# Masking the first rows' diagonals on TensorE, idle products in their waits, and another order in the drain

### What is the reference?

```python
def attn(x, Wq, bq, Wk, bk, Wv, bv, Wo, bo, gamma, beta):
    q, k, v = split_heads(x @ Wq + bq), split_heads(x @ Wk + bk), split_heads(x @ Wv + bv)
    att = einsum('bhtd,bhsd->bhts', q, k) / sqrt(16)
    att = softmax(where(tril(ones((T, T))), att, -inf))
    o = einsum('bhts,bhsd->bhtd', att, v)            # heads joined: B, T, 256
    y = o @ Wo + bo
    return (y - mean(y)) * rsqrt(var(y) + 1e-5) * gamma + beta

def ffn(x, k0, k1, k2, s0, s1, s2):                  # k: booleans, w = where(k, 1, -1)
    h = concatenate([x, -x], -1)
    h = relu(s0 * h @ w0) * 2                        # 512 -> 1024
    h = relu(s1 * h @ w1) * 2                        # 1024 -> 1024
    return s2 * h @ w2                               # 1024 -> 256

x = x + attn(layernorm(x), ...)                      # x: 16 x 512 x 256
x = x + ffn(layernorm(x), ...)
```

### What does the change do?

- In rows 0 to 2 (FILL = 3) TensorE first writes a mask (0 or -32768 times 32768) into the diagonal units' banks and the scores are accumulated on it; VectorE reduces the bank directly. ScalarE's copy and POOL's mask of these units go. From row 3 on the diagonals are as before.
- In iterations 0 and 1, and in iteration 2 before step 62, TensorE has after most units two products of 512 columns into psV that nothing reads (idle_work).
- The FFN weights' expansion on POOL stands at the end of iteration -1 instead of its start; the difference of the first layer's weights on VectorE stands in iteration 1, step 20, instead of at the end of iteration -1.
- In iteration 0, row 1's x is transposed at steps 13 and 17 instead of 2 and 5, and its q and k made at steps 26, 38, 51 and 64 instead of 11, 18, 24 and 31. In iterations 1 and 2 q and k are read out earlier after their product.
- In the drain, the last two rows have further banks (psA for the transposed z, psV for the second half of the output, psB beside psC for the last row's layers), and in the iterations past the last row's attention the third layer of the row before stands ahead of the last row's first layer, with the last row's projection and norms 16 steps later.

```diff
+    MASK = 2.0 ** 15
+    FILL = 3
+    IDLE_WORK = 2
...
+        LAST_MIX = "3" * 16 + "1" * 16
...
+        def xt_steps(i):
+            return (13, 17) if isinstance(i, int) and i == 0 else X_AT
+        def qk_steps(i):
+            return (26, 38, 51, 64) if isinstance(i, int) and i == 0 else QK_AT
...
+        def late(i):
+            return isinstance(i, int) and i > B
+        def z_steps(i):
+            return (73, 74) if late(i) else Z_AT
+        def own_step(i, step):
+            return step - 16 if late(i) else step
+        def finish_steps(i):
+            return (MIX_AT + 8, MIX_AT + 16) if late(i) else FINISH_AT
+        def mix(i):
+            return LAST_MIX if late(i) else MIX
...
+        def last(c):
+            return isinstance(c, int) and c == B - 1
+        def c_bank(c, w):
+            return (psC if w % 4 < 2 or not last(c) else psB)[:, w % 2, :]
+        def out_bank(c, half):
+            return psV[:, :] if isinstance(c, int) and c >= B - 2 and half else psC[:, 2, :]
+        def z_bank(c, k):
+            return psA[:, k, :] if isinstance(c, int) and c >= B - 2 else psC[:, 2, :]
...
+            pool.affine_select(out=mask_unit[:, :], in_=mask_unit[:, :], compare_op=ALU.not_equal, fill=MASK, base=0,
+                               pattern=[[-1, P]], channel_multiplier=1)
+            pool.affine_select(out=mask[:, :, :], in_=mask[:, :, :], compare_op=ALU.is_ge, fill=-MASK, base=0,
+                               pattern=[[0, NT], [-1, P]], channel_multiplier=1).then_inc(s_mask, 1)
...
                     rstd(ln1, 0)
-                    ffn_weights()
...
+                    if not looped and i == -1 and step == STEPS - 1:
+                        ffn_weights()
                     for u in range(NS):
                         if step == UNIT_AT[u]:
-                            if a is not None and u % 5 in (0, 2):
+                            if a is not None and past(a, FILL - 1) and u % 5 in (0, 2):
                                 diagonal(a, heads(u // 5, u % 5 // 2))
...
+            def masked_max(a, u):
+                dve.wait_ge(s_s, NS * a + u + 1)
+                dve.tensor_reduce(rm_diag[:, :, heads(u // 5, u % 5 // 2), :],
+                                  score_bank(a, u)[:, :, :].rearrange("p e (n t) -> p e n t", n=NT), AX.X,
+                                  ALU.max).then_inc(s_dm, 1)
...
-                            if step == QK_AT[j] + (2 if past(i, 2) else 5):
+                            if step == qk_steps(i)[j] + (2 if past(i) else 5):
                                 qk_low(an, j)
...
-                    if not looped and i == -1 and step == 95:
+                    if not looped and i == 1 and step == 20:
                         w0_difference()
...
+                    masked = not past(a, FILL - 1)
+                    if masked:
+                        if u == 0 and not past(a):
+                            pe.wait_ge(s_mask, 1)
+                        for e in range(2):
+                            pe.matmul(score_bank(a, u)[:, e, :], mask_unit[:, :],
+                                      mask[:, :, :].rearrange("p n t -> p (n t)"), start=True, stop=False)
...
+                late_row = isinstance(c, int) and c >= B - 2
+                if late_row and t == 0:
+                    pe.wait_ge(s_cl, 2 * KF * c + KF + 2 * q + 2)
...
+            def idle_work(i, step):
+                if i:
+                    pe.wait_ge(s_mT, i)
+                    pe.wait_ge(s_o, NG * (i - 1) + sum(t < step for t in PV_AT))
+                if i == 2 and step > PROJECT_AT[1]:
+                    pe.wait_ge(s_y, 2)
+                for n in range(IDLE_WORK):
+                    pe.matmul(psV[:, :], identh[:, :], mask[:, :, :].rearrange("p n t -> p (n t)"), start=True, stop=True)
...
+                            if not looped and (0 <= i < 2 or i == 2 and step < MIX_AT) and step not in PV_AT and not (
+                                    i == 2 and PROJECT_AT[0] <= step < PROJECT_AT[1] + 6):
+                                idle_work(i, step)
```

More of the change, by code:

```diff
@@ L78, in layer_kernel @@
         vv = [sb(f"vv{n}", [P, NT, H * W + 15], f32) for n in range(2)]
+        mask_unit = sb("mask_unit", [P, P], f16)
+        mask = sb("mask", [P, NT, P], f16)
         diag = [sb(f"diag{n}", [P, 2, NT, P], f32) for n in range(2)]
@@ L152, in layer_kernel @@
         s_s = sem("scores_in_psum")
+        s_mask = sem("mask_ready")
         s_off = sem("max_off_diagonal")
@@ L253, in piece_at, with ends @@
             if step < L2_AT:
-                layer = MIX[step - MIX_AT]
-                return layer == "1", int(layer), MIX[:step - MIX_AT].count(layer)
+                layer = mix(i)[step - MIX_AT]
+                return layer == "1", int(layer), mix(i)[:step - MIX_AT].count(layer)
             return True, 2, step - L2_AT
-        def ends(step):
-            first, layer, f = piece_at(step)
+        def ends(i, step):
+            first, layer, f = piece_at(i, step)
             if layer == 1 and f % KC == KC - 1:
@@ L407, in iteration @@
                                 pack(b, 1 - par, g)
-                    if cr is not None and step == FINISH_AT[0] + 1:
+                    if cr is not None and step == finish_steps(i)[0] + 1:
                         store(cr, 1 - par, 0)
@@ L414, in iteration @@
                         shift(a, par)
-                    if cr is not None and step == FINISH_AT[1] + 1:
+                    if cr is not None and step == finish_steps(i)[1] + 1:
                         store(cr, 1 - par, 1)
@@ L461, in diagonal @@
             def diagonal(a, p):
-                pool.wait_ge(s_dc, HP * a + p + 1)
+                pool.wait_ge(s_dc, HP * (a - FILL) + p + 1)
                 pool.sem_inc(s_seen, 1)
@@ L471, in iteration @@
                     rstd(ln1, 0)
-                    ffn_weights()
                 for step in range(STEPS):
-                    if c is not None and step == Y_STATS_AT[-1] + 1:
+                    if c is not None and own_step(i, step) == Y_STATS_AT[-1] + 1:
                         rstd(lny, c)
-                    if c is not None and step == Z_NORM_AT[0] - 2:
+                    if c is not None and own_step(i, step) == Z_NORM_AT[0] - 2:
                         rstd(ln2, c)
@@ L537, in diagonal @@
                 act.wait_ge(s_s, NS * a + u + 1)
-                if past(a) or p > 1:
+                if past(a, FILL) or p > 1:
                     act.wait_ge(s_dm, HP * a + p - 1)
@@ L559, in z_high @@
                 act.wait_ge(s_z, 2 * c + k + 1)
-                act.activation(zT[0][:, k, :], z_bank(), ACT.Copy).then_inc(s_zh, 1)
+                act.activation(zT[0][:, k, :], z_bank(c, k), ACT.Copy).then_inc(s_zh, 1)
             def ffn_high(c, w):
@@ L564, in ffn_high @@
                 h = (h1 if w < KF else h2)[0]
-                act.activation(h[:, w % KF, :], c_bank(w), ACT.Relu).then_inc(s_ch, 1)
+                act.activation(h[:, w % KF, :], c_bank(c, w), ACT.Relu).then_inc(s_ch, 1)
             def iteration(i, par, looped=False):
@@ L571, in iteration @@
                 for step in range(STEPS):
-                    first, w = ends(step - 1)
+                    first, w = ends(i, step - 1)
                     row = c if first else cr
@@ L586, in iteration @@
                     for k in range(KC):
-                        if c is not None and step == Z_AT[k] + 1:
+                        if c is not None and step == z_steps(i)[k] + 1:
                             z_high(c, k)
-                        if an is not None and step == X_AT[k] + 1:
+                        if an is not None and step == xt_steps(i)[k] + 1:
                             x_high(an, k)
                     for j in range(4):
-                        if an is not None and step == QK_AT[j] + (1 if past(i, 2) else 3):
+                        if an is not None and step == qk_steps(i)[j] + (1 if past(i) else 3):
                             qk_high(an, j)
@@ L867, in iteration @@
                                 off_max(a, u)
-                    first, w = ends(step - 2)
+                            if step == UNIT_AT[u] + 1 and u % 5 in (0, 2) and not past(a, FILL - 1):
+                                masked_max(a, u)
+                    first, w = ends(i, step - 2)
                     row = c if first else cr
@@ L873, in iteration @@
                         for u in range(NS):
-                            if step == UNIT_AT[u] + 5 and u % 5 in (0, 2):
+                            if step == UNIT_AT[u] + 5 and u % 5 in (0, 2) and past(a, FILL - 1):
                                 diag_max(a, heads(u // 5, u % 5 // 2))
@@ L878, in iteration @@
                     for k in range(KC):
-                        if an is not None and step == X_AT[k] + 2:
+                        if an is not None and step == xt_steps(i)[k] + 2:
                             x_low(an, k)
```

(92 more changed lines are left out.)

23 lines of the change are left out of this document (10 added, 13 removed).

### What did one profiled run look like?

The page is one execution under the profiler, slowest core; times in us unless marked ns, Lnnn a source line. Parts: engine busy times, 40 slices in busy tenths (PEclk is TensorE's granted clock), DMA queues, the critical chain, the costliest instruction groups (busy, mean ns, idle before and its releaser), DMA issues. The chain is left out here.

```text
span 1439.9 us, 27800 instructions
## 1 busy us (share of the span) xinstructions
PE 1299.4 (90%) x9810; PEld 642.7 (45%) x9810; DVE 941.4 (65%) x1813; ACT 757.6 (53%) x980; POOL 438.5 (30%) x708
## 2 busy tenths in 40 slices
PE   4565769999999999999999999999999999989898
PEld 2222324454545445454545445454545444444454
DVE  6856476867676676767576776767576775744351
ACT  2346465655656565656645565656646564635121
POOL 3224242324242332323232333323232332313100
PEclk9777779999999999999999999999999999999999
DMA  6201203030312203040312213030302112020200
GB/s 187 74 17 53 85 24 114 17 136 16 102 43 83 73 34 111 20 135 16 112 33 86 69 43 102 24 131 16 115 31 86 52 59 72 24 69 24 67 15 15
DMA packets 70372, 93.04 MB, mean 65 GB/s; under 512 B 11244, under 2 KB 41548, under 8 KB 70220
## 3 DMA queue, kind: packets, MB, share of 16 engines
q1 hardware_dynamic: 70220, 91.09, 19.3%
HBM read 36.97 MB, written 25.69 MB: 44 GB/s over the span
## 5 line engine op out<-in xcount | busy, mean ns | idle before, releaser
L532 ACT ACTIVATE probs<-psB,exp_scale 128x1024 f32<-128x1024 f32 x320 | 356.1, 1113 | 259.5 <-PE psB L1074 258.6
L1153 PE MATMUL psC<-h1h,w 128*128 128x512 f16 x1024 | 391.4, 382 | 5.7 <-issue 5.7
L1153 PE MATMUL psC<-h1l,w 128*128 128x512 f16 x1024 | 389.1, 380 | 0.0
L457 POOL TENSOR_SCALAR_AFFINE_SELECT probs<-probs 128x256 f32<-128x256 f32 (+1 forms) x448 | 195.7, 450 | 375.9 <-ACT probs L532 375.4
L465 POOL TENSOR_SCALAR_AFFINE_SELECT diag<-diag 128x1024 f32<-128x1024 f32 x128 | 140.3, 1096 | 400.0 <-ACT diag L540 400.0
L540 ACT ACTIVATE diag<-psA 128x1024 f32<-128x1024 f32 x118 | 120.9, 1024 | 118.5 <-PE psA L1010 118.0
L1094 PE MATMUL psV<-probs,vv 128*32 128x512 f32 (+3 forms) x2048 | 159.1, 453 | 5.2 <-POOL probs L457 5.2
L1153 PEld LDWEIGHTS psC<-h1h,w 128*128 128x128 f16 x1024 | 100.1, 98 | 141.7 <-issue 54.4
L796 DVE TENSOR_REDUCE rm_diag<-diag 128x8 f32<-128x1024 f32 x128 | 154.6, 1208 | 1.6 <-POOL diag L465 1.2
L1010 PE MATMUL psA<-kS,qS 64*128 64x128 f16 (+2 forms) x1648 | 118.6, 247 | 35.6 <-DVE rm_off L787 28.6
L843 DVE SCALAR_TENSOR_TENSOR h1l<-psC,h1h 128x512 f16<-128x512 f32 x128 | 86.7, 687 | 94.2 <-ACT h1h L565 93.5
(11 more groups left out here) (177 smaller groups left out, 1786.5 us busy)
## 6 DMA issues: line engine op xcount, KB each, us to landing
outs<-osum SPq DMA_DIRECT2D x64, 256.0 KB, 2.2
x_in<-in_L_attn_x SPq DMA_DIRECT2D x16, 512.0 KB, 6.0
qS<-qkh SPq DMA_DIRECT2D x32, 256.0 KB
kS<-qkh SPq DMA_DIRECT2D x32, 256.0 KB, 2.9
att<-outs SPq DMA_DIRECT2D x32, 256.0 KB
rsum<-recips SPq DMA_DIRECT2D x32, 256.0 KB
x<-in_L_attn_x SPq DMA_DIRECT2D x16, 512.0 KB, 6.9
out<-x SPq DMA_DIRECT2D x32, 256.0 KB, 2.2
```

What stands on the lines that cost most here:

```text
L457: last = pool.affine_select(out=d, in_=d, compare_op=ALU.is_ge, fill=0.0, base=0, pattern=[[0, d.shape[1]], [1, P]], channel_multiplier=-1)
L532: act.activation(probs[:, slot(par, u), :, :], psB[:, :, :], ACT.Exp, scale=exp_scale[:, 0:1]).then_inc(s_exp, 1)
L1153: last = pe.matmul(c_bank(m), w1[:, k, m * P:(m + 1) * P], h1[part][:, k, :], start=(k == 0 and part == 0), stop=(k == KF - 1 and part == 1))
```

### How long did it take before?

| | before |
|---|---|
| median of 3 runs | 1449.5 us (1446.92 to 1450.89) |
| the profiled execution's own time | 1441.66 us |
| span of that execution | 1439.9 us, mean granted clock 0.96 |
| TensorE (PE) busy | 1299.4 us, 90% |
| VectorE (DVE) busy | 941.4 us, 65% |
| ScalarE (ACT) busy | 757.6 us, 53% |
| POOL busy | 438.5 us, 30% |
| diagonal copy on ScalarE, mean of one | 1024 ns |
| diagonal mask on POOL, mean of one | 1096 ns |
| diagonal maximum on VectorE, mean of one | 1208 ns |

### Faster or slower?

The kernel now needs 3.0% less time.

| | before | changed |
|---|---|---|
| median | 1449.97 us (1446.92 to 1450.89, 4 runs) | 1407.08 us (1397.38 to 1412.26, 4 runs) |
| ratio | | 0.9698, 95% interval 0.9665 to 0.9731 |
| the profiled execution's own time / its span | 1441.66 / 1439.9 us | 1397.38 / 1395.7 us |
| mean granted clock | 0.96 | 0.991 |
| TensorE (PE) busy | 1299.4 us | 1305.5 us |

The forecast was 1415 us with a range of 1401 to 1432 us. In five further runs beside the experiments the changed kernel took 1406.93 us, 0.9716 of before (0.9695 to 0.9737).

A forecast was written before the change was run, and what follows sets the result against it. The prediction took the head to be bound by a chain of waits between TensorE, ScalarE and VectorE, stretched by a low clock. Its terms, 8 + 11 + 8 + 8 = 35 us less, gave 1415 us, range 1401 to 1432.

The forecast's parts named there:

- 8, 11 and 8 us for rows 0, 1 and 2: Head: predicted savings of 8 us in row 0, 11 us in row 1 and 8 us in row 2.
- In row 0 VectorE stays the limit with the same reductions: Row 0: VectorE, busy 30.30 of 36 us, remains the limit; 8 us less from the transposes' wait and weight difference.
- The 4.56 us in which row 1's transposes stopped TensorE, and the weight difference, leave row 0: Row 0: TensorE's 4.56 us stop ends and the weight difference leaves VectorE, together 8 us less.
- A full clock takes 2 us from each of four PV groups: Row 1: full clock takes some 2 us from each of four PV groups, part of row 1's 11 us.
- The way to slower: Head: idle products don't lift the clock; some 45 pairs cost 40 us against 25 won, 1465 us; chance of slower 0.05.
- The drain: 8 us: Drain: second-layer products fill the 6.33 us reciprocal wait, new banks remove 0.76 us, shorter gaps elsewhere: 8 us less.
- Rows 3 to 13 unchanged: Middle of the kernel: rows 3 to 13 were forecast to stay unchanged.

The follow-up runs named there:

- the start's old order: Changed kernel with weights' expansion, weight difference, row 1's x, q and k, and q/k read-outs of rows 1 and 2 at old places: 1421.76 us, 0.9796 of before.

### Why was the prediction right in sign and range, and which terms were off?

The kernel went from 1449.97 to 1407.08 us, 43 us less, where 35 were forecast (1415 us, 1401 to 1432). The main cause is that TensorE no longer waits for other engines at the two ends of the kernel: between the profiled executions 27.8 us come from rows 0 to 2 and 14.2 us from the drain (24.4 to 27.8 and 13.0 to 15.1, if every profile with the same code in that part is taken). In the head most comes from two parts, against 1406.9 us for the changed kernel beside them. With the diagonals masked on POOL again and the weights' expansion at its old place the kernel took 1421.3 us; with the start's old order 1421.8. In the drain it is the order: with that alone put back the kernel took 1420.8 us.

- **8, 11 and 8 us for rows 0, 1 and 2.** The ends of these rows moved so that they gave 11.2, 11.6 and 5.0 us. The total, 27 against 27.8, was right, but in part by luck: the mask's share in row 0 was left out, and the clock's share was put too high (both below).
- **In row 0 VectorE stays the limit with the same reductions, so row 0's sum has nothing for the mask.** This step failed. Before, VectorE was busy 37.53 of 45.30 us in row 0, so it had waits; with the mask back on POOL, and the weights' expansion ahead of it as in the kernel before, row 0 itself was 5.0 us longer. Only after the change is VectorE nearly full there, 32.64 of 35.70 us.
- **The 4.56 us in which row 1's transposes stopped TensorE, and the weight difference, leave row 0.** Right: with the old order the wait was back with 4.59 us and row 0 ended 9.5 us later, some 1.6 of them scatter ahead of row 0. What lay behind the wait was not told: a piece of row 1's norm stands on POOL behind the weights' expansion, and could begin only when that ended, at 38.54 us instead of 35.01.
- **A full clock takes 2 us from each of four PV groups.** Right in kind, too large in size: the groups of row 0 took 2.65, 3.65, 4.47 and 4.49 us before and 2.36 us each after, 15.26 and 9.44 us in all, so 5.8 us and not 8. And the clock is only in part the idle products'. Without them the four groups took 13.23 us at a granted clock of 0.82, yet the kernel took 1412.4 us, only 5.4 more, with intervals that overlap. Row 1 got 4.7 us longer at a clock of 0.83 against 0.97; row 0 did not, and its clock was 0.91 either way. The Trainium skill, "TensorE: Matmul & The Clock Gate", section "HAM oscillation — how this bites in real kernels", describes bursts of products with waits between them falling back to the half rate. The trace agrees: before, where TensorE was busy 19 to 23 of 36 us, the clock was 0.70 and 0.73 in the mean and the slowest PV group took 4.49 us against 2.29 near the end.
- **The way to slower: the idle products don't lift the clock, and some 45 pairs at 0.9 us delay the chain.** It did not occur. There were 44 pairs; the clock in the first two stretches of rows 0 and 1 rose to 0.91 and 0.95 (without the pairs to 0.91 and 0.86, so in row 0 it is not they that lifted it), and the head without them was not shorter but 2.7 us longer, within its scatter.
- **The drain: 8 us.** The mechanism was right, and this was the term most mis-sized: 14.2 us, of which 11.1 went again when the old order alone was put back. The forecast counted the 6.33 us wait for the spread reciprocals and 0.76 us at the end, with a little for shorter gaps. TensorE's idle time from the last PV group to the end fell by 11.4 us (15.1 to 3.7), and its busy time by 2.9. Of that, 1.8 us is the projection, which came out of the wait at the half rate: 3.78 us before, 1.99 now.
- **Rows 3 to 13 unchanged.** From the end of row 2's scores to the end of row 15's the two profiles differ by 2.2 us, inside a scatter of 11 us between profiles.

### What carries over to other kernels?

At the ends of a pipeline count a wait together with what follows it: the products behind it ran at half the clock here, and work that could fill it lay in the same queue a few steps further on. Before moving a piece to another engine or place, look at what it will stand in front of: at its new place the weights' expansion stood in front of nothing that TensorE waited for only because the diagonals had left POOL, and with them back it made TensorE wait 8.78 us. Idle products can hold TensorE's clock, but look first at what the clock is without them: here they raised it from 0.83 to 0.97 in one row, worth 4.7 us, and in the row before it the rest of the change had already done so.

### What did the runs show of the hardware?

A VectorE operation on 128x4 elements took 2.10 us in the changed kernel with the start's old order, and 0.17 us when POOL was idle. It started at 36.36 us, during POOL's weight expansion, and ended at 38.46; the next POOL instruction, which had started at 36.54, 0.18 us after it, ended at 38.44. So it was held while POOL ran, and an operation that came later on POOL went first. Two other runs show the hold: in the kernel before such an operation ended at 38.57 us and POOL's at 38.55, and in the run with the mask on POOL and the weights first one that started during the POOL operation took 0.84 us and ended at 38.40, POOL's at 38.38. Not every small operation is held: one on 128x1 elements took 0.15 us at 27.42 us, during the same expansion. The hold cost the kernel nothing that the trace shows, since the next piece of that norm stood on POOL behind the same expansion.

The Trainium skill, "SBUF — State Buffer", section "Who interferes with whom", has such a block: VectorE's tensor_scalar in its two-port mode and POOL exclude each other for a whole instruction. The trace agrees with the block; whether this operation ran in that mode no run here shows. The page lets the one that issues first go first, and here that holds only if VectorE's turn came after the next POOL instruction was already in.
